# A sandwich of windowed attention and a mixture of experts: rows loaded ahead of the query weights, first keys ahead of the second tile, and outputs in the value bank

## The diff under test

1. The rows, the identity and the key weight are loaded from SP in one queue, tile 1 ahead of the first two query weights; ScalarE issues no load at the start.
2. TensorE makes the first keys ahead of the transposes of tile 1, and a projection does its low-weight part ahead of the part with the low rows. The count of split weights follows the order in which they are split (`SPLIT_ORDER`), not their index; the split of the key weight on GpSimd comes ahead of the fourth reciprocal root.
3. The normalisation of the halo and of tiles 2 and 3 moves from ScalarE to VectorE.
4. The rest of the values and all outputs (`IN_Y`) take the value bank and no longer turn with the three rotating ones, with waits of their own.
5. Between the chunks: the second half of the values from chunks 8 and 9 to 10 and 12, output 1 from chunk 12 to 11, the splits of the output weight, the residual, the scaling of y and the emptying of the probabilities in other places. The wait ahead of the large loads of the expert weights is for the second half of the value rows.

```diff
 SETS = 6
-SHIFTED = [n for n in range(SETS) if n != META_SET]
+SHIFTED = [1, 3]
...
 PARTS = 2 + REP
+SPLIT_ORDER = [K_PART, *range(Q_PART, PARTS), V_PART]
...
 SLOTS = range(CHUNKS)
+OUT_SLOTS = [6, 11, 15]
...
-    uses = [(("xT", 0), "t0"), (("xT", 1), "t1"), (("xT", 2), "t2"), (("xT", 3), "s2"), (("k", 0), "s0"),
+    uses = [(("xT", 0), "t0"), (("xT", 1), "t1"), (("xT", 2), "t2"), (("k", 0), "s0"), (("xT", 3), "s2"),
...
             7: [("q", 5)],
-            8: [("q", 6), ("vT", 1)],
-            9: [("q", 7), ("vm", 1), ("vr", 1)],
-            10: [("x2T", 0)],
-            12: [("out", 1)],
+            8: [("q", 6)],
+            9: [("q", 7)],
+            10: [("vT", 1), ("x2T", 0)],
+            11: [("out", 1)],
+            12: [("vm", 1), ("vr", 1)],
...
     rotation += [("pm", CHUNKS - 1), ("pr", CHUNKS - 1), ("inv", TILES - 1), ("x2T", TILES - 2)]
-    uses += [(use, f"t{(i + 1) % T_BANKS}") for i, use in enumerate(rotation)]
+    i = 0
+    for use in rotation:
+        i += use not in IN_Y
+        uses.append((use, "y" if use in IN_Y else f"t{i % T_BANKS}"))
...
+
+IN_Y = {("vr", 0), ("vr", 1), ("out", 0), ("out", 1), ("out", 2)}
...
             before = [u for u in ORDER[:at] if BANK_OF[u] == BANK_OF[use]]
-            if use == ("out", TILES - 1):
-                pe.wait_ge(y_ready, TILES)
+            if use == ("vr", 0):
+                pe.wait_ge(q_first, 2)
...
                 wait_emptied(pe, before[-1])
+            if BANK_OF[use] == "y" and use[0] == "out":
+                pe.wait_ge(y_ready, use[1] + 1)
+            if use == ("vr", 1):
+                pe.wait_ge(y_ready, 2)
...
             sp.dma_start(x_all[:, 1, :], ins["x_rows"][1]).then_inc(ld_x0, 16)
+            sp.dma_start(ident[:, :], ins["ident"]).then_inc(ld_eye, 16)
             sp.dma_start(x_meta[:, :], ins["x_meta"]).then_inc(ld_meta, 16)
+            sp.dma_start(w_raw[:, K_PART, :, :], ins["w_kv"][:, K_PART]).then_inc(ld_w[K_PART], 16)
             sp.dma_start(x_all[:, 2, :], ins["x_rows"][2]).then_inc(ld_x1, 16)
-            sp.dma_start(w_raw[:, Q_PART + 1, :, :], ins["w_q"][:, 1]).then_inc(ld_w[Q_PART + 1], 16)
...
             sp.dma_start(cs[0][:, :, K_COLS[0]], ins["cs0"][:, :, K_COLS[0]]).then_inc(ld_cs0[0], 16)
+            sp.dma_start(w_raw[:, Q_PART, :, :], ins["w_q"][:, 0]).then_inc(ld_w[Q_PART], 16)
+            sp.dma_start(w_raw[:, Q_PART + 1, :, :], ins["w_q"][:, 1]).then_inc(ld_w[Q_PART + 1], 16)
...
-            wait_full(sp, ("vr", 1))
+            wait_full(sp, ("vT", 1))
...
                 pe.wait_ge(xTh_ready, newest + 1)
-                pe.wait_ge(w_hi_ready, m + 1)
+                pe.wait_ge(w_hi_ready, SPLIT_ORDER.index(m) + 1)
...
                     nc.tensor.matmul(bank[:, 0:n], w_hi[:, m, c, :], xT_hi[:, c, cols], start=(c == 0), stop=False)
+                pe.wait_ge(w_lo_ready[m], 1)
+                for c in range(KC):
+                    nc.tensor.matmul(bank[:, 0:n], w_lo[:, m, c, :], xT_hi[:, c, cols], start=False, stop=False)
...
                 for c in range(KC):
-                    nc.tensor.matmul(bank[:, 0:n], w_hi[:, m, c, :], xT_lo[:, c, cols], start=False, stop=False)
-                pe.wait_ge(w_lo_ready[m], 1)
-                for c in range(KC):
-                    last = nc.tensor.matmul(bank[:, 0:n], w_lo[:, m, c, :], xT_hi[:, c, cols], start=False, stop=(c == KC - 1))
+                    last = nc.tensor.matmul(bank[:, 0:n], w_hi[:, m, c, :], xT_lo[:, c, cols], start=False, stop=(c == KC - 1))
...
                     pe.wait_ge(y_ready, t)
-                else:
-                    pe.wait_ge(q_first, 2)
+                    wait_emptied(pe, ("out", t - 1))
...
             pe.wait_ge(ld_eye, 16)
-            for n in range(4):
+            for n in range(3):
...
             keys(0)
+            x_transposes(3)
...
                 if c == 10:
+                    value_rows(1)
                     x2_transposes(0)
-                if c in (6, 12, 15):
-                    out_product(c // 5 - 1)
-                if c == 8:
-                    value_rows(1)
-                if c == 9:
+                if c in OUT_SLOTS:
+                    out_product(OUT_SLOTS.index(c))
+                if c == 12:
...
             def normalise_in(n):
-                if n in SET_OF[2:]:
-                    wait_full(act, ("xT", SET_OF[SET_OF.index(n) - 2]))
...
-            act.dma_start(ident[:, :], ins["ident"]).then_inc(ld_eye, 16)
-            act.dma_start(w_raw[:, K_PART, :, :], ins["w_kv"][:, K_PART]).then_inc(ld_w[K_PART], 16)
-            act.dma_start(w_raw[:, Q_PART, :, :], ins["w_q"][:, 0]).then_inc(ld_w[Q_PART], 16)
-            normalise_in(0)
...
                     empty_queries(c - 3)
-                if c == 9:
+                if c == 11:
                     empty_value_rows(1)
-                if c == 10:
+                if c == 13:
...
                 exps(c, range(KV // 2))
-                if c % REP == 1 and c > REP:
+                valued = c % REP == 1 and c > REP
+                if valued:
                     empty_inverses(c // REP - 1)
-                if c:
+                if c and not valued:
...
                 exps(c, range(KV // 2, KV))
-                if c == 3:
-                    normalise_in(4)
-                    normalise_in(5)
+                if valued:
+                    empty_p(c - 1)
...
                     widen_inverses(c // REP - 1)
-                if c in (3, 4):
-                    wo_high(c - 3)
+                if c in (2, 4):
+                    wo_high(c // 4)
...
             def w_low(m):
-                pool.wait_ge(w_hi_ready, m + 1)
+                pool.wait_ge(w_hi_ready, SPLIT_ORDER.index(m) + 1)
...
             rsqrt_in(2)
+            w_low(K_PART)
             rsqrt_in(3)
-            w_low(K_PART)
...
                     rsqrt_in(5)
-                if c in (3, 4):
-                    wo_low(c - 3)
+                if c == 4:
+                    pool.wait_ge(xn_ready[SET_OF[-1]], 1)
+                    wo_low(0)
+                if c == 5:
+                    wo_low(1)
...
                     y_low(c // REP - 1)
-                if c in (7, 13):
+                if c in (7, 12):
...
                 if c in (8, 14):
-                    rsqrt(var_x1, c // 6, "x1", rs_x1)
+                    rsqrt(var_x1, c // 7, "x1", rs_x1)
...
-            def normalise_meta():
-                n = META_SET
+            def normalise_in(n):
+                rows = rows_of(n)
                 dve.wait_ge(rs_in, n + 1)
-                nc.vector.tensor_scalar(xn_rows(n), x_rows(n), mv_in[0:META, n, 0:1], rs_in_sb[0:META, n:n + 1], ALU.subtract, ALU.mult).then_inc(xn_ready[n], 1)
+                if n in SET_OF[2:]:
+                    wait_full(dve, ("xT", SET_OF[SET_OF.index(n) - 2]))
+                nc.vector.tensor_scalar(xn_rows(n), x_rows(n), mv_in[0:rows, n, 0:1], rs_in_sb[0:rows, n:n + 1], ALU.subtract, ALU.mult).then_inc(xn_ready[n], 1)
...
             variance_in(1)
-            shift_in_of(0)
+            normalise_in(0)
+            shift_in_of(1)
             variance_in(META_SET)
-            shift_in_of(1)
-            normalise_meta()
+            normalise_in(META_SET)
+            xT_low(0)
             variance_in(3)
+            xT_low(1)
             shift_in_of(3)
-            xT_low(0)
-            xT_low(1)
             xT_low(META_SET)
+            rope_in_bank(("k", 0), K_PART, kT[:, K_COLS[0]], K_COLS[0], k_roped[0])
             xT_low(3)
-            rope_in_bank(("k", 0), K_PART, kT[:, K_COLS[0]], K_COLS[0], k_roped[0])
...
             for c in SLOTS:
-                if c in (4, 10):
-                    empty_values(c // 10)
-                if c in (7, 13):
+                if c in (4, 13):
+                    empty_values(c // 13)
+                if c in (7, 12):
                     out_bias(c // 6 - 1)
-                if c == 5:
-                    xT_low(4)
-                    xT_low(5)
...
                     variance_in(c + 3)
-                if c == 3:
-                    shift_in_of(4)
-                    shift_in_of(5)
+                if c == 5:
+                    xT_low(4)
+                    xT_low(5)
...
                     swap_keys()
-                if c in (7, 13):
-                    variance_attn(c // 6 - 1)
+                if c == 13:
+                    residual(1)
+                if c % REP == 1 and c > REP:
+                    y_scaled(c // REP - 1)
...
                     inverses(c // REP - 1)
-                if c in (8, 14):
-                    residual(c // 6 - 1)
-                    variance_x1(c // 6 - 1)
...
                     empty_p(c - 1)
+                if c == 3:
+                    normalise_in(4)
+                    normalise_in(5)
+                if c in (7, 12):
+                    variance_attn(c // 6 - 1)
+                if c == 8:
+                    residual(0)
```

(4 more changed lines are left out.)

## What the kernel has to compute

```python
x = x + layernorm(attn(layernorm(x), Wq, bq, Wkv, bkv, Wo, bo))
x = x + layernorm(ffn(layernorm(x), gate_w, wd, bd, wu, bu, ws_d, bs_d, ws_u, bs_u))

# attn: 16 heads of 32, 4 key/value heads, rope on q and k; a query sees the 128 positions
#       up to its own and the first 16 (meta)
scores = einsum('bhqd,bhkd->bhqk', q, k) * scale      # masked with -inf
y = softmax(scores) @ v;  return y @ Wo + bo

# ffn: 8 experts of width 128, the top 2 by a softmax router, and one shared expert
down = einsum('td,ebd->teb', x, wd) + bd
h = gelu(down) * combine[:, :, None]
out = einsum('teb,edb->td', h, wu) + combine @ bu + gelu(x @ ws_d.T + bs_d) @ ws_u.T + bs_u
```

## Where the time went without the edit

| | us |
|---|---|
| time, median of 3 runs | 170.16 (169.88 to 170.88) |
| the profiled execution's own time | 170.62 |
| its span on core 0, the slowest | 168.8 |
| spans of the eight cores | 166.9 to 168.8 |
| PE busy | 138.3 (82%) |
| DVE busy | 108.6 (64%) |
| ACT busy | 91.9 (54%) |
| POOL busy | 60.5 (36%) |

### One profiled run, no edit

One profiled execution on the slowest core, in us unless ns is written; L12 is line 12 of the kernel. 1 busy time (PEld: TensorE's weight loads), 2 busy tenths in 40 slices (PEclk: granted clock), 3 DMA queues, 4 the chain that ended last, 5 costly groups with the idle time before them and its releaser, 6 DMA issues.

```text
span 168.8 us, 3160 instructions; the slowest of 8 cores (166.9 to 168.8 us)
## 1 busy us (share of the span) xinstructions
PE 138.3 (82%) x1124; PEld 111.9 (66%) x1124; DVE 108.6 (64%) x353; ACT 91.9 (54%) x241; POOL 60.5 (36%) x70
## 2 busy tenths in 40 slices
PE   0062988986979999968987899989989999999950
PEld 0042977764568876846655678979978888887830
DVE  0436489985375698489579788889843331448573
ACT  3083544789868277689465743403577352745051
POOL 0124659832527666160013025128000430452162
PEclk9999999999999999999999999999999999999997
DMA  6899960000000000008995000024000000000033
GB/s 112 185 224 239 319 224 2 0 2 0 4 0 4 0 0 4 2 2 297 323 286 222 0 0 4 0 62 126 0 4 0 0 0 0 0 0 0 4 119 130
DMA packets 4895, 12.24 MB, mean 72 GB/s; under 512 B 1024, under 2 KB 2048, under 8 KB 4496
## 3 DMA queue, kind: packets, MB, share of 16 engines
q1 hardware_dynamic: 4304, 10.92, 21.1%
q10 hardware_dynamic: 432, 0.59, 2.3%
q0 software_dynamic: 144, 0.52, 1.0%
HBM read 10.99 MB, written 1.05 MB: 71 GB/s over the span
## 4 chain that ended last, share of the span: by engine, by line
PE 56%; ACT 11%; POOL 10%; DVE 8%; DMA 6%; issue 5%; SPq 1%; POOLq 1%; DVEq 0%; ACTq 0%
PE t_bank L571 9%; PE s_bank L547 9%; DMA x_all<-x_rows 6%; ACT probs L695 5%; PE y_bank L462 4%; POOL w_lo L890 4%; PE s_bank L423 3%; PE t_bank L432 3%; PE t_bank L547 3%; PE y_bank L571 2%; PE t_bank L374 2%; PE t_bank L380 2%; PE t_bank L377 2%; PE t_bank L436 2%; PE t_bank L472 2%
## 5 line engine op out<-in xcount | busy, mean ns | idle before, releaser
L695 ACT ACTIVATE probs<-s_bank,neg_max 128x208 f32<-128x208 f32 x64 | 27.3, 439 | 15.7 <-DVE neg_max L1085 11.1
L1085 DVE CUSTOM_DVE_ANT_0 s_bank<-s_bank,mask_sb 128x208 f32<-128x208 f32 x64 | 22.1, 405 | 3.1 <-PE s_bank L423 3.0
L976 POOL TENSOR_TENSOR wu_lo<-wu_raw,wu_hi 128x512 fp32r<-128x512 f32 x6 | 8.3, 1385 | 27.1 <-ACT wu_hi L644 27.1
L423 PE MATMUL s_bank<-kT,qT 32*64 32x208 f32 x256 | 13.0, 359 | 5.2 <-ACT probs L695 2.8
L1076 DVE COPY pT_rest<-t_bank 80x512 f32<-80x512 f32 x16 | 10.9, 682 | 4.6 <-PE t_bank L436 4.4
L695 ACT ACTIVATION_READ_ACCUMULATOR probs<-s_bank,neg_max 128x1 f32 x64 | 13.4, 210 | 0.0
L1291 DVE TENSOR_TENSOR h_sb<-g_sb,s_bank 128x512 f32<-128x512 f32 x8 | 5.4, 684 | 10.5 <-PE s_bank L564 10.5
L423 PEld LDWEIGHTS s_bank<-kT,qT 32*64 32x64 f32 x256 | 5.1, 129 | 10.6 <-ACT probs L695 4.4
L547 PE MATMUL s_bank<-x2T_hi,wd_hi 128*128 128x256 f32 (+1 forms) x36 | 11.7, 326 | 0.0
L547 PE MATMUL s_bank<-x2T_lo,wd_hi 128*128 128x256 f32 (+1 forms) x36 | 11.5, 319 | 0.0
L547 PE MATMUL s_bank<-x2T_hi,wd_lo 128*128 128x256 f32 (+1 forms) x36 | 11.5, 318 | 0.0
(11 more groups left out here) (207 smaller groups left out, 399.8 us busy)
## 6 DMA issues: line engine op xcount, KB each, us to landing
wd_raw<-wd SPq DMA_DIRECT2D x1, 2304.0 KB, 11.3
wu_raw<-wu SPq DMA_DIRECT2D x1, 2304.0 KB, 17.3
wo_raw_sb<-wo SPq DMA_DIRECT2D x1, 1024.0 KB, 10.3
x_all<-x_rows SPq DMA_DIRECT2D x3, 256.0 KB, 6.0
w_raw<-w_q SPq DMA_DIRECT2D x3, 256.0 KB, 7.7
out_rows<-x_all SPq DMA_DIRECT2D x3, 256.0 KB, 2.1
cs_sb<-cs SPq DMA_DIRECT2D x2, 272.0 KB, 10.2
x_all<-x_rows SPq DMA_DIRECT2D x1, 512.0 KB, 9.0
```

Of the source, the lines that this page charges most:

```text
L423: last = nc.tensor.matmul(s_bank[g][h * HALF:(h + 1) * HALF, 0:WINDOW], qT[head, r, group, at:at + HALF], kT[head, WINDOW_AT[b]:WINDOW_AT[ ...
L695: nc.scalar.activation(probs[:, c % 2, g, :], s_bank[g][:, 0:WINDOW], ACT.Exp, bias=neg_max[:, c % 2, g:g + 1], scale=-1.0, accum_out=row_ ...
L976: nc.gpsimd.tensor_tensor(wu_lo[:, e % BUFS, :], wu_raw[:, e, :], wu_hi[:, e % BUFS, :].bitcast(F32), ALU.subtract).then_inc(wu_lo_ready, 1)
L1085: nc.vector.tensor_tensor_reduce(out=s_bank[g][:, 0:WINDOW], in0=s_bank[g][:, 0:WINDOW], in1=mask_sb[:, c // REP, :], scale=-SCALE, scalar ...
```

## Timing with the edit

The kernel now needs 3.2% less time.

The changed kernel takes 165.12 us (median of 4 runs) where the kernel before takes 170.08 on the same chip; the ratio is 0.9679, with a 95% interval from 0.9613 to 0.9744, so 5.5 us less (4.4 to 6.6). One of the four executions, with 175.81 us, was in a slower state in which the cores of one die show a lower clock, and the ratio goes by the others (164.05, 164.73 and 165.5). The profiled execution's own time is 164.05 us, its span 162.3 us on core 6, the slowest; the others lie between 159.7 and 161.4.

The account below looks back on a forecast made before the run. It took loads and preparation of x and weights as the first bound, then chunks where TensorE, ScalarE and VectorE alternate, then unchanged expert matmuls. 170.16 minus 5 (start) minus 1 (chunks) gave about 164; forecast 164.0 us, range 161.5 to 167.0.

Parts of the forecast that it names:

- The start, as a mechanism: Loads and first keys: tile 0 at about 5.7 us, tile 1 about 9, keys end near 14, first scores near 19.
- The wait of a low part on the value weight: Last query weight's low part at the start: its 1.88 us wait goes, and the second scores gain about 1 us more.
- The start as a term of the sum: Everything up to the scores: 4 to 5 us at the first, about 1 us more at the second, together about 5.
- The chunks as a term: Between the chunks: ScalarE work leaves where it ends the chain, VectorE gets normalisations and value bank new waits; 1 us net gained.
- The value bank's new waits: Between the chunks, in the slower case: new waits for the value bank add 0.5 us at each of the four tiles.
- way to the other side: Start gains nothing, query weights late; value bank waits and VectorE's 1 us add time: 173 us; chance of slower 0.04.

## Afterwards

### Why the sum came out right and its split wrong

The prediction was 164.0 us against a measured 165.12 and 0.9679 of before: the range and the direction held. It put 5 us on the start and 1 us on the work between the chunks. The runs put 3.6 us of the measured 5.5 on the work between the chunks and 1.9 us on the start on top of it, so the sum came out by luck: two errors of opposite sign. The marks of four kernels show it (medians of the eight cores, us; a product is that of the values, one for each tile):

| | first scores | product 1 | product 3 | product 4 |
|---|---|---|---|---|
| before | 21.16 | 43.81 | 81.68 | 95.82 |
| the start alone | 18.52 | 41.04 | 80.88 | 95.03 |
| the work between the chunks alone | 21.34 | 41.33 | 77.57 | 90.90 |
| both, the changed kernel | 18.61 | 38.67 | 74.92 | 89.72 |

Up to product 1 the two parts add (2.8 and 2.5 us, together 5.1). Behind it the start loses 2 us by itself, and 1.5 us of what it adds to the other part. Step by step:

**The start, as a mechanism: right.** The prediction said that rows ahead of weights bring tile 0 at 5.7 us and tile 1 at about 9, that the keys end near 14 and that the first scores begin near 19. Measured on the slowest core: 4.7, 9.9, 13.5 and 19.74 us (before: 7.2, 13.1, 19.8 and 23.27). The wait of a low part on the value weight was found rightly too: with the count put back in the changed kernel the third scores begin at 29.06 instead of 26.3 us (medians). Its size was not: 4 to 5 us at the first scores were counted from one core, on which tile 1 came at 13.1 us where the seven others took it up at 10.8 to 11.5. In the medians of the cores the first scores come 2.6 us earlier.

**The start as a term of the sum, 5 us: wrong.** The start alone, on the kernel before, measured 170.21 us, a ratio of 1.0021 (1.0004 to 1.0037): nothing. On top of the new chunks it is worth the difference between 0.979 (0.9714 to 0.9866) and 0.9679 (0.9613 to 0.9744), about 1.9 us with intervals that meet. The step that failed is that all microseconds won ahead of the chunks reach the end. They don't, for two reasons. First, the chunks that follow wait for ScalarE. The 1 us that the new count won at the second scores is gone by the first product with the values: from the third scores to there the early start alone needs 14.3 us where the kernel before needs 13.5. What is won at the first scores does come that far: from them to product 1 it is 21.5 to 21.6 us with the early start and 21.4 before, at full clock. Second, the granted clock. In the kernel with the start alone it fell to 0.50 for 6.8 us between 71 and 81 us on five cores. On the slowest this came right behind a stretch where TensorE was 2.72 us of 4 busy and ScalarE 4.00 of 4. Scores, transposes and the output product ran at 1.2 GHz, and the tile took 19.9 us instead of 17.3. Before, six cores had a fall at 38 to 45.5 us, of some 3.4 or 6.8 us, and there it cost between nothing and 0.7 us: the stretch from the third scores to the fourth product is 66.2 us with the short one, 66.9 with the long one and 66.3 without. ScalarE ended much of the chain there on core 0, which may be why, but that isn't shown: in the changed kernel with ScalarE's work put back, a fall of 3.4 us at 38 to 42.5 us cost 0.9 to 1.45 us. So a fall of the same length costs more or less by where it comes.

The Trainium skill, "TensorE: Matmul & The Clock Gate", Part 1, says that the default state of the gate on TensorE's clock is half rate and that activity releases it, and that this gate has two levels only. The level of 0.50 in these windows agrees with the second. As to the first, TensorE did not stand idle ahead of the fall: on the slowest core with the start alone it was 68% busy from 70 to 74 us, and its longest wait there was 0.85 us.

**The chunks as a term, 1 us: wrong, the main cause.** The changes between the chunks alone measured 166.05 us, 0.979 of before: 3.6 us of the 5.5, and 4.9 us of the stretch from the third scores to the fourth product with the values (61.4 us on the slowest core against 66.28). This is the main cause of the measured gain. It has two parts. ScalarE's relief (two normalisations and 1.05 us of split moved away from where it ended the chain): with it undone in the changed kernel the stretch is 64.2 us instead of 61.65 at full clock, and the kernel 1.7 us slower. By the marks from the first scores on the relief is worth 1.9 us rather than 2.5. And the placing: product 2 follows product 1 by 18.95 us instead of 20.5 to 21.3, with 1.5 us of value rows moved out of it, and the stretch that took them in, from product 2 to product 3, stays at 17.3 us. They fill time in which TensorE had waited during a run of five microseconds of ScalarE work (from 72.9 to 77.9 us of the kernel before). The rest of what product 2 gains, some 0.9 us, isn't traced to one of the moved pieces. This second part is read from the marks of the traces; the placing was not run by itself. The prediction had counted the removed instructions of ScalarE but not this: it took the moved TensorE work as the same work elsewhere, when it went from a full stretch to an idle one.

**The value bank's new waits: not seen.** The prediction's way to the other side had them cost 0.5 us at each tile. No wait for the value bank stands among TensorE's waits between 19 and 100 us in the changed kernel.

**Why the two errors cancelled.** The start was taken some 3 to 5 us too high, the chunks 2.6 us too low by the time of the chunks alone and 3.9 by their stretch. Of the chunks' 4.9 us the changed kernel shows only 2.4 (63.87 against 66.28), for two reasons. With the early start seven of eight cores have a fall of the clock at 81 to 87 us that the chunks alone have on none, and it costs 1.6 us. The other 0.9 us is the early second scores given back by product 1 (12.7 us from the third scores on core 6, 11.8 with the chunks alone). Core 3, without it, needs 13.3 us from product 3 to product 4 and ends at 159.7 us; the others need 14.9 and end at 160.5 to 162.3. Here are its windows, and under them those of core 6:

```profile
78.00:82.00 4.00, 2.66 (x41) 1.45 (x39) 3.93 (x16) 2.91 (x12) 1.64 (x2) 1.00 0.96 301
82.00:86.00 4.00, 4.00 (x24) 3.43 (x25) 2.21 (x9) 2.24 (x9) 0.17 (x1) 1.00 0.17 74
```

```profile
78.00:82.00 4.00, 3.12 (x40) 2.02 (x40) 3.68 (x12) 3.33 (x12) 1.27 (x1) 1.00 0.95 320
82.00:86.00 4.00, 3.54 (x20) 2.86 (x21) 3.01 (x13) 2.67 (x11) 0.55 (x1) 0.66 0.36 152
```

What decides on which core the clock falls stays open. Core 3 was the less busy of the two in the 4 us ahead (2.66 us against 3.12) and kept its clock, and the program is the same.

### What to carry to other kernels

An early start is worth what the stretch behind it lets through: look in the trace for the engine that ends the chain there before counting microseconds won at the front. A piece of TensorE work put where TensorE waits for another engine is free; moved there from a full stretch it is worth its whole length, here 1.5 us as read from the marks. Marks at the same instruction on every core, with the clock of each stretch, split a gain better than the chain of the slowest core, which may be an exception among the cores, as it was here at the start. Undoing pieces one by one doesn't add up when the same event needs all of them, or when a clock fall comes and goes with them.

### What the runs showed of the hardware

The granted clock went to 0.50 and back in the middle of dense work, for about 3.4 us or 6.8 us in the kernels' chunks, on different cores of the same execution. A fall between 37 and 45.5 us cost nothing to 0.7 us before the change and with the start alone, and 0.9 to 1.45 us in the changed kernel with ScalarE's work put back. One of 6.8 us within 71 to 81 us cost 2.5 us, and one of 3.4 us at 81 to 87 us cost 1.6 us. It was on seven, some or none of the cores depending on small shifts of the program: on seven cores of the changed kernel at 81 to 87 us, on none once ScalarE's work was put back (three then had one at 38 to 42.5 us), and on none between 20 and 100 us with the chunks alone.
